# VectorE takes over four normalisations of a spiking block, g is computed ahead of its proof, and GpSimd's weight split moves

### What does this kernel compute?

```python
x = x + attn_a(layernorm(x))
x = x + moe(layernorm(x))
x = x + srwkv(layernorm(x))
x = x + moe(layernorm(x))

def lif_step(v, x_t):                 # one token
    v = v + (x_t - v) * 0.5
    s = spike(v - 1.0)                # 1.0 where v >= 1
    return v * (1.0 - s), s

def srwkv(x):                         # R, K, V = x Wr^T, x Wk^T, x Wv^T
    r, k, v = lif_scan(R), lif_scan(K), lif_scan(V)
    h = h * 0.9 + k * v;  y = r * h   # token by token
    x1 = layernorm(x + y Wo^T) * g1 + b1
    s1 = lif_scan(x1 W1^T + bias1)    # 512 hidden features
    ffn = lif_scan(s1 W2^T + bias2)
    return layernorm(x1 + ffn) * g2 + b2

def moe(x):
    for e in range(8):
        h = silu(x W1[e]) * (x W3[e])
        out += combine[:, e] * (h W2[e])
```

### Which lines change?

- `normalise` on ScalarE and the `shift` column of GpSimd's `rstd` go. z of half B, x1 of both halves and the norm in front of A2 are normalised by VectorE: `z_norm(B)` between the keep factors and the scans of `rkv_check(A)`, `x1_norm` within the segment chains, `norm_in(A2)`.
- `g_tokens` waits for the third mismatch tile (`wrong_found`) and not for `proved`; the new `g_proved` waits for the count and, if it is not zero, does g again. Its one-column matmul releases `g_ps`.
- In A2 `ffn_check(B)` moves behind the gate products of expert 4, joined with `out_check(B)`; `count_ffn`, `count_out` and `g_tokens` of half B stand together after expert 5; `features(B2)` stands after expert 7 and before A2's last `down`, and A2's last `add` moves into B2.
- GpSimd's lif2 split waits for two weighed experts of A1.
- The warmers ahead of `count_rkv(B)` wait for the last step of half B's rkv chain; other counts of warmers are changed.
- In the attention part the two bias matmuls stand in place of three warmers, ahead of the transposes; ScalarE makes the taps before the third expert split; `norm_in(A1)` comes before `residual(B)`.

```diff
@@ TensorE, attention
-                keep_warm(3)
+                pe.wait_ge(s.taps_done, 1)
+                twice_over = proj_w.unsqueeze(1).to_broadcast([P, HT, C])
+                for bank in (side1, side2):
+                    mm(bank[:, 0:HN], bias_w[:], twice_over, start=True, stop=False)
...
-                pe.wait_ge(s.taps_done, 1)
                 for h, bank in ((A, side1), (B, side2)):
-                    twice_over = proj_w.unsqueeze(1).to_broadcast([P, HT, C])
-                    mm(bank[:, 0:HN], bias_w[:], twice_over, start=True, stop=False)
                     pe.wait_ge(of_half[h].attT_done, 1)
@@ TensorE, g
+            def g_tokens(h):
+
+                pe.wait_ge(s.twice_done, 1)
+                pe.wait_ge(of_half[h].wrong_found, 3)
+                if h == B:
+                    pe.wait_ge(of_half[A].lo_done, MOES)
+                for n, j in enumerate(tiles_of(h)):
+                    where, t = side0[:, n * P:(n + 1) * P], slice(j * P, (j + 1) * P)
+                    mm(where, x1T[:, t], ident, start=True, stop=False)
+                    mm(where, d_spike[:, 0, t], twice[:], start=False, stop=True)
+
+            def g_proved(h):
 
                 no, to = check_no(BEHIND, h), of_half[h]
                 pe.wait_ge(s.wrong_read, no + 1)
...
                     lif2(h, to.redone_ps)
+                    pe.wait_ge(to.proved, BEHIND + 1)
+                    g_tokens(h)
+                mm(side2[:, 0:1], warmer[:, 0:P], warmer[:, 0:1], start=True, stop=True).then_inc(to.g_ps, 1)
@@ TensorE, the order
-            keep_warm(15, side1)
+            keep_warm(13, side1)
             z_features(B)
-            keep_warm(4)
+            keep_warm(2)
             rkv_products(B)
-            keep_warm(1)
             count_rkv(A)
...
             ffn_in(A)
+            pe.wait_ge(of_half[B].chain, scan_steps(WARM_RKV, LONG))
+            keep_warm(14)
             count_rkv(B)
-            keep_warm(4)
+            keep_warm(3)
             block_out(B)
-            keep_warm(13)
+            keep_warm(12)
             ffn_in(B)
...
-            redo_out(A)
+            g_tokens(A)
             keep_warm(3)
-            g_tokens(A)
+            g_proved(A)
...
-            mixture(A2, None, {4: lambda: count_ffn(B), (4, 1): lambda: ffn_out(B),
-                               5: lambda: count_out(B), (6, 1): lambda: redo_out(B),
-                               6: lambda: g_tokens(B)})
+            mixture(A2, None, {(4, 1): lambda: ffn_out(B),
+                               5: lambda: (count_ffn(B), count_out(B), g_tokens(B)), (6, 0): lambda: g_proved(B),
+                               7: lambda: features(B2)})
             down(A2, E - 1)
             add(A2, E - 2)
-            add(A2, E - 1)
-            features(B2)
-            mixture(B2, None, {})
+            mixture(B2, None, {(0, 0): lambda: add(A2, E - 1)})
@@ GpSimd
+            pool.wait_ge(s.weighed, 2)
             pool.wait_ge(s.lif_w_loaded, LIF_LOADS)
             st.did(g.tensor_copy(lif2_part[:, 0], lif2_f[:]))
@@ VectorE
             residual(A, side1)
+            norm_in(A1)
             residual(B, side2)
-            norm_in(A1)
...
-            rkv_check(A)
+            rkv_check(A, lambda: z_norm(B))
             rkv_b = rkv_segments(B, LONG)
-            go_on(rkv_b, 8)
+            go_on(rkv_b, 6)
             running.append(rkv_b)
             x1_stats(A)
-            go_on(rkv_b, 6)
-            go_on(rkv_b, 18)
+            go_on(rkv_b, 4)
+            x1_norm(A)
+            go_on(rkv_b, 14)
             ffn_a = ffn_segments(A, LONG)
...
-            go_on(ffn_a, 12)
+            go_on(ffn_a, 9)
             x1_stats(B)
-            go_on(ffn_a, 20)
+            go_on(ffn_a, 3)
+            x1_norm(B)
+            go_on(ffn_a, 14)
...
-            meanwhile(6)
-            meanwhile(6)
+            meanwhile(4)
+            norm_in(A2)
+            meanwhile(4)
             split_in(A2)
...
                 ffn_spikes(B)
-                ffn_check(B)
-
-            mixture(A2, None, {(3, 1): ffn_b_end, 4: lambda: out_check(B), 6: lambda: g_stats(B)})
-            x3_stats(B)
+
+            mixture(A2, None, {(3, 1): ffn_b_end, 4: lambda: (ffn_check(B), out_check(B)), 5: lambda: g_stats(B),
+                               6: lambda: x3_stats(B)})
             norm_in(B2)
```

More of the change, by code:

```diff
@@ L4 @@
 from collections import namedtuple
-LayerNorm = namedtuple("LayerNorm", "stats mv var rstd shift has_var has_rstd")
+LayerNorm = namedtuple("LayerNorm", "stats mv var rstd has_var has_rstd")
 Unit = namedtuple("Unit", "no moe half")
@@ L185, in ln_set @@
                              var=sb(name + "_var", [P, TILES]), rstd=sb(name + "_rstd", [P, TILES]),
-                             shift=sb(name + "_shift", [P, TILES]),
                              has_var=[sem(f"{name}_has_var{h}") for h in range(parts)],
@@ L250, in scaled_before, with scan_steps @@
             return sum(weighed_aside(aside) for aside in ASIDE if aside.no < u.no) + min(e, weighed_aside(u))
+        def scan_steps(warm, seg):
+            return 2 * (warm + seg) - 1
         def nothing(*_):
@@ L564, in ffn_out @@
                 lif2(h, to.lif2_ps)
-            def redo_out(h):
+            def g_tokens(h):
[8 more added lines that the diff above has]
+            def g_proved(h):
                 no, to = check_no(BEHIND, h), of_half[h]
@@ L668, in attention @@
                 last.then_inc(s.v_copied, 1)
-                for g in range(GROUPS - 1):
+                for g in range(GROUPS - 2):
                     split_experts(g)
@@ L674, in attention @@
                 last.then_inc(s.taps_done, 1)
+                split_experts(GROUPS - 2)
                 act.wait_ge(s.gate_loaded, 16)
@@ L737, in mixture @@
                     weigh(u, E - 1)
[L739 to L743, removed]
             def read_count(check, h):
@@ L776, in rkv_fill @@
                         .then_inc(to.rkv_filled, 1)
-            def x1_norm(h):
-                normalise(ln_a, x1n, lambda n, j: side1[:, n * C:(n + 1) * C], h, of_half[h].x1n_done)
             def ffn_fill(h):
@@ L815, in _ @@
             copy_sum(B1, acc)
-            normalise(ln_z, z_tok, lambda n, j: moe_out[0][:, j], B, of_half[B].z_done)
             z_features(B)
@@ L819, in _ @@
             read_count(IN_FRONT, A)
-            x1_norm(A)
             ffn_fill(A)
             read_count(IN_FRONT, B)
-            x1_norm(B)
             ffn_fill(B)
@@ L827, in _ @@
             count_behind(A)
-            normalise(ln_res[1], resn, lambda n, j: res[1][:, j], A, of_half[A].resn_done)
             features(A2)
-            mixture(A2, {(4, 0): lambda: ffn_keep(B), 4: lambda: out_fill(B), 5: lambda: count_behind(B)})
-            features(B2)
+            mixture(A2, {(4, 1): lambda: ffn_keep(B), 4: lambda: out_fill(B), 5: lambda: count_behind(B),
+                               7: lambda: features(B2)})
             mixture(B2, {(0, 0): lambda: copy_sum(A2, moe_out[1])})
@@ L854, in _, with rstd @@
             g.memset(seg_v[0][:], 0.0).then_inc(s.zeros, 1)
-            def rstd(ln, tiles, n=0, shift=False):
+            def rstd(ln, tiles, n=0):
                 part_of = slice(tiles[0], tiles[-1] + 1)
                 pool.wait_ge(ln.has_var[n], 1)
[L859 to L869, removed]
+                st.did(g.tensor_scalar(ln.var[:, part_of], ln.mv[:, part_of, 1], LN_EPS, None, ALU.add))
+                st.settle()
+                g.tensor_tensor(ln.rstd[:, part_of], ln.var[:, part_of], minus_half[:, part_of], ALU.pow)\
+                    .then_inc(ln.has_rstd[n], 1)
             def lo_experts(n):
@@ L985, in _ @@
             x2_with_bias(A)
-            rstd(ln_z, tiles_of(B), B, shift=True)
+            rstd(ln_z, tiles_of(B), B)
             prove_in_front(A)
             x2_with_bias(B)
-            rstd(ln_a, tiles_of(A), A, shift=True)
+            rstd(ln_a, tiles_of(A), A)
             prove_in_front(B)
-            rstd(ln_a, tiles_of(B), B, shift=True)
+            rstd(ln_a, tiles_of(B), B)
             prove_behind(A)
             rstd(ln_g, tiles_of(A), A)
-            rstd(ln_res[1], tiles_of(A), A, shift=True)
+            rstd(ln_res[1], tiles_of(A), A)
             prove_behind(B)
@@ L1254, in scan, with rescan @@
                                             layer.x[:, c, first:first + HN], start, ALU.mult, ALU.add)
-            def rescan(layer, h, guess=None):
+            def rescan(layer, h, guess=None, between=nothing):
                 n, kept = layer.u.shape[1], []
@@ L1261, in rescan @@
                     meanwhile()
+                between()
                 if h == B:
@@ L1293, in z_norm, with rkv_check @@
                 normalise(ln_z, lambda j: z_tok[:, j], lambda j: moe_out[0][:, j], tiles_of(h), of_half[h].z_done, h)
-            def rkv_check(h):
-                rescan(rkv, h)
+            def rkv_check(h, between=nothing):
```

(4 more changed lines are left out.)

### What did one profiled run look like?

How to read it: one execution, slowest core, us unless ns; L and a number is a source line. 1 busy time by engine, 2 the same in 40 slices (tenths; PEclk the granted TensorE clock), 3 DMA queues, 4 the chain that set the end, 5 groups by cost and what they waited for, 6 DMA issues and landing times.

```text
span 197.4 us, 3220 instructions; the slowest of 8 cores (196.7 to 197.4 us)
## 1 busy us (share of the span) xinstructions
PE 155.1 (79%) x1015; PEld 122.7 (62%) x1021; DVE 151.7 (77%) x624; ACT 68.5 (35%) x188; POOL 29.6 (15%) x66
## 2 busy tenths in 40 slices
PE   7899979999999997772006963766889699889992
PEld 2656769998999964431003432232689589689991
DVE  2686598666599999689999988989997873647662
ACT  4279033333455422227000173001345424344330
POOL 4248790000300003120000200004000000300000
PEclk9999999999999999999555799699999969999999
DMA  5898000000000000000000000000000000000000
GB/s 118 210 336 292 20 2 0 3 2 0 3 0 2 0 3 0 3 0 0 0 0 2 0 3 0 0 0 0 0 3 3 0 0 5 0 27 0 5 0 27
DMA packets 2818, 5.27 MB, mean 27 GB/s; under 512 B 368, under 2 KB 1648, under 8 KB 2672
## 3 DMA queue, kind: packets, MB, share of 16 engines
q1 hardware_dynamic: 2800, 5.06, 8.7%
HBM read 4.80 MB, written 0.26 MB: 26 GB/s over the span
## 4 chain that ended last, share of the span: by engine, by line
PE 44%; DVE 35%; ACT 8%; issue 7%; POOL 4%; POOLq 0%; DVEq 0%; ACTq 0%
PE down_bank L425 11%; DVE seg_v L1227 8%; PE down_bank L316 6%; DVE warm_u L1217 5%; DVE hidden L1158 4%; PE up_a L304 3%; PE up_b L304 2%; PE up_b L306 2%; DVE rkv_u L1217 2%; PE up_b L305 2%; ACT f_steps L790 2%; PE up_a L305 2%; PE up_a L306 2%; DVE experts_f L1253 2%; PE side L310 2%
## 5 line engine op out<-in xcount | busy, mean ns | idle before, releaser
L425 PE MATMUL down_bank<-down_w,hidden 128*128 128x128 f32 x256 | 35.3, 282 | 2.2 <-DVE acc L1173 1.1
L316 PE MATMUL down_bank<-warmer 128*128 128x512 bf16 x113 | 33.3, 431 | 2.9 <-ACT wrong_sink L749 1.4
L425 PEld LDWEIGHTS down_bank<-down_w,hidden 128*128 128x128 f32 x256 | 32.1, 196 | 3.7 <-issue 3.5
L316 PEld LDWEIGHTS down_bank<-warmer 128*128 128x128 bf16 x118 | 12.2, 108 | 17.3 <-issue 8.5
L1227 DVE SCALAR_TENSOR_TENSOR seg_v<-warm_u 128x64 f32<-128x64 f32 (+2 forms) x106 | 21.1, 212 | 1.2
L688 ACT ACTIVATE silu<-up_a 128x256 f32<-128x256 f32 x32 | 12.3, 386 | 27.4 <-PE up_a L306 22.8
L304 PE MATMUL up_a<-x_hi,experts_lo 128*128 128x256 f32 x56 | 18.8, 337 | 2.0 <-DVE hidden L1158 1.9
L488 PE MATMUL side<-mismatch,ones_b 128*1 128x256 bf16 x16 | 3.4, 324 | 21.4 <-DVE mismatch L1283 15.3
L1158 DVE TENSOR_TENSOR hidden<-silu,up_a 128x256 f32<-128x256 f32 x32 | 13.3, 417 | 7.3 <-ACT silu L688 7.2
L304 PE MATMUL up_b<-x_hi,experts_lo 128*128 128x256 f32 x64 | 18.5, 289 | 0.5 <-DVE hidden L1158 0.4
L306 PE MATMUL up_b<-x_lo,experts_hi 128*128 128x256 f32 x64 | 18.3, 285 | 0.0
(11 more groups left out here) (238 smaller groups left out, 316.0 us busy)
## 6 DMA issues: line engine op xcount, KB each, us to landing
experts_f<-in_experts SPq DMA_DIRECT2D x4, 512.0 KB, 10.3
down_w<-in_down SPq DMA_DIRECT2D x1, 1024.0 KB, 12.4
x_tok<-in_x SPq DMA_DIRECT2D x1, 256.0 KB, 3.0
attn_w<-in_attn_w SPq DMA_DIRECT2D x1, 256.0 KB, 5.0
rkvo_w<-in_rkvo SPq DMA_DIRECT2D x1, 256.0 KB, 10.0
lif_w<-in_lif_w SPq DMA_DIRECT2D x1, 256.0 KB, 10.6
lif_f<-in_lif_w SPq DMA_DIRECT2D x1, 256.0 KB, 12.3
out_x<-moe_out SPq DMA_DIRECT2D x2, 128.0 KB, 1.8
```

The source lines that it names most:

```text
L316: mm(bank[:], warmer[:, 0:P], warmer[:], start=True, stop=True)
L425: last = mm(down_bank[:, at * C:(at + 1) * C], hidden[:, e % 2, c, j * P:(j + 1) * P], down_w[:, e, c], start=(c == 0), stop=(c == CHUNKS ...
```

### How long did it take before?

| what | value |
|---|---|
| time, median of 3 runs | 201.23 us (201.19 to 201.36) |
| profiled execution, its own time | 199.15 us |
| its span, slowest of 8 cores | 197.4 us |
| TensorE busy | 155.1 us (79%) |
| VectorE busy | 151.7 us (77%) |
| ScalarE busy | 68.5 us (35%) |
| GpSimd busy | 29.6 us (15%) |
| chain that ended last: PE / DVE / ACT / issue / POOL | 44% / 35% / 8% / 7% / 4% |

### What did the forecast say?

Bounds: TensorE and the first mixture's start in front, VectorE from 91 to 118 us, handovers between checks and gate products in A2. Front 1.5, LIF part 1.6, tail 0.9: 201.2 - 4.0 = 197.2 us, range 194.9 to 199.9.

### What happened to the run time?

Run time went down by 3.2%.

The changed kernel takes 194.6 us (median of 4 runs, 194.32 to 194.93) against 201.3 us before; the ratio is 0.968, with a 95% interval of 0.9656 to 0.9705. That is 6.7 us less; 4.0 us were forecast, and the time lies 0.3 us under the range. The profiled execution alone tells less: 194.87 us after and 199.15 us before, with spans of 193.1 and 197.4 us. So 4.3 us are seen in the two traces, and 2.4 us are not. Where those are is the main question of the experiments.

What follows compares the result with a forecast made beforehand.

Steps and rivals of the forecast that it cites:

- the LIF part: LIF part ahead of A2: four handovers each about 0.6 us shorter, against four new VectorE normalisations; A2 starts 1.6 us earlier.
- the base of the sum: Whole kernel: the summed gain of 4.0 us was subtracted from 201.2 us, giving 197.2 us.
- the front: Up to A1's first products: some 0.9 us from moving GpSimd's split, plus bias matmuls and earlier norm_in(A1); 1.5 us.
- the tail: End of A2: gate products ahead of the four scans, features(B2) ahead of the last down and add; net 0.9 us.
- with TensorE held by the proof: A2's tail before the change: a gate product waited 3.03 us while the proof held TensorE.
- The other half of the front: Front: two bias matmuls, 0.60 us in the row for one, leave the projection's path; norm_in(A1) stops waiting for half B.
- The terms came with the signs that were written: LIF part: shorter handovers, new VectorE normalisations, half A's scan delayed, more of half B's scan alternated, A2 1.6 us earlier.
- The way to slower that the prediction named: A2: longer VectorE block starves TensorE, clock falls, 2.4 us of new VectorE work paid; near 203 us; slower 0.06.

### Why was the prediction right in its direction and too small?

**The main cause.** The kernel became 6.7 us faster for two reasons. The path on one core shortened: 4.3 us between the spans of the two profiled executions, of which 1.1 us lie in mixture A1, 2.1 us in the LIF part and 1.1 us between mixture A2's start and the end. And the slowest of the eight cores is late less often: in the kernel before it lies 1.7 us above the median core in the timed executions (199.2 against 197.5 us), after the change 0.6 us (192.8 against 192.25 us). The two do not add up to the whole: the median core itself won about 0.5 us more in the timed executions than in the profiled ones (5.25 against 4.8 us). With single parts undone the changed kernel took 198.0 us (A2's old order), 197.85 us (the LIF part's normalisations and warmers) and 195.7 us (GpSimd's split of the lif2 weights), so all three carry the gain, A2's order and the LIF part most.

**The step that failed: the base of the sum.** The prediction took 4.0 us of path, worked out from the rows of the profiled execution, from the timed 201.2 us, and put what a late core costs at nothing. In the two traces that sum is nearly what came: 4.3 us. Part of this is luck, as the front was put too high and the LIF part and the tail too low. But the profiled execution of the kernel before took 199.15 us, 2.1 us under its timed median, and the prediction passed over these two numbers. The traced execution had no late core (slowest 197.4 us, median 197.1 us); the timed ones had (199.2 and 197.5 us). In the trace TensorE's clock fell on some cores and not on others behind the same gap: with the granted clock at 0.50 a stretch of A2 took 15.2 us, with 1.00 it took 13.65 us, in one execution. With eight matmuls on zeros (warmers) put into that gap alone, the kernel before took 13.67 us there on all cores and 0.8 us less in all, with an interval from 0.1 to 1.6 us. So a late core's clock is shown for that part. That the rest of the 2.4 us, which the spans do not show, comes from the same thing in the LIF part is argued: stretches there differ among cores before the change (13.63 to 14.48 us to half A's g statistics) and agree after it (13.37 us), and with those warmers in A2 a core that ran at 0.50 through the last 6 us of that stretch took 15.30 us, one with 1.00 through the last 3 us took 13.66 us. Which of the edits keeps the clock up there is not settled: with the normalisations back on ScalarE and the new warmers kept, four of eight cores still took 10.0 us and more to half A's spikes, and four took 8.76 us.

**A row that was misread.** The prediction said that a gate product waited 3.03 us "with TensorE held by the proof". TensorE was not held: between 159 and 163 us it was busy without a break, at a granted clock of 0.50 and 0.68. On a core with the full clock the same wait was 1.46 us. A wait of VectorE on ScalarE on TensorE names who came last and not why TensorE was slow; the clock of that stretch had to be read beside it. In the new order the proof does matter: with g of half B computed behind it again the changed kernel took 197.0 us. Of that 0.7 us is path; the clock fell on six of eight cores.

**The front, 1.5 us forecast, about 1.0 us measured.** With GpSimd's split of the lif2 weights put back alone the changed kernel took 195.7 us, and A1 took 22.64 us in place of 21.56 us. The prediction priced this by one row, VectorE's second expert split (2.10 against 1.21 us). In the kernel before, GpSimd's split slowed the norm of half B too (1.89 us); with it put back it hit that norm (1.81 against 0.60 us) and a subtraction of two columns (1.01 against 0.16 us), and A1 was again 1.1 us longer. The Trainium skill's page "SBUF — State Buffer", section "Who interferes with whom", says that a VectorE instruction with two SBUF inputs contends with a GpSimd instruction that reads SBUF, and that a `tensor_scalar` in a 2-port mode does too; the trace agrees with that for the expert split and the subtraction (1.21 to 2.10, 0.16 to 1.01 us), and for the norm (0.60 to 1.81 us) if it runs in such a mode, which no row shows. The other half of the front, the two bias matmuls ahead of the transposes and the earlier norm of half A, brought nothing on the median core: attention to A1's x_lo took 9.95 us before and 10.07 us after. On five of eight cores what ended last there is VectorE's first expert split, behind which half A's residual stands. VectorE's timeline of the changed kernel, core 3 (10.07 us), then core 5 (9.22 us):

```profile
18.14 3.42 DVE L1032 TENSOR_TENSOR experts_lo<-experts_f,experts_hi 128x1024 fp32r<-128x1024 f32 x1
...
21.48 0.41 DVE L1092 TENSOR_TENSOR res<-side,x_plus_b 128x256 f32<-128x256 f32 x1
```

```profile
18.72 1.28 DVE L1032 TENSOR_TENSOR experts_lo<-experts_f,experts_hi 128x1024 fp32r<-128x1024 f32 x1
...
21.08 0.42 DVE L1092 TENSOR_TENSOR res<-side,x_plus_b 128x256 f32<-128x256 f32 x1 [1.08 <-PE side L383]
```

GpSimd works through its own expert splits at that time. In either kernel VectorE's split took 3.4 us on five cores and 1.2 to 1.3 us on three, and only on those three did the stretch get shorter, from 9.67 to between 9.1 and 9.2 us. The prediction read 1.21 us as the split's time "alone"; it had read one of the three, and GpSimd was at work there too. The term was taken from TensorE's path, which does not end last on most cores.

**The LIF part, 1.6 us forecast, 2.1 us measured.** The terms came with the signs that were written: x1's statistics of half A 1.1 us sooner, half B's scan longer (the stretch between the two statistics grew from 26.19 to 27.23 us), and 1.0, 0.3 and 0.7 us won back in the three stretches behind it. That half B's scan grew by the delayed scan of half A and by the steps that are alternated is argued. The four normalisations on a nearly full VectorE did not show as busy time (151.6 after, 151.7 us before).

**A2's tail, net 0.9 us forecast, 1.1 us in the traces, 3.4 us in time.** Some steps of half B's ffn chain did move into A2 and cost 1.65 us there (12.42 to 14.07 us), and the gate products in front of the checks more than paid for it. The two parts are coupled: with A2's old order the 14.06 us stayed, and with the normalisations back on ScalarE it was 12.43 us again and the next stretch 11.44 in place of 10.29 us. So the sums by place are not the worth of each edit; on cores with the full clock A2's order alone is worth 2.4 us. The rest of its 3.4 us is the clock: with the old tail in the changed kernel, four of eight cores fell to a clock of about 0.5 and lost 1.5 us. The way to slower that the prediction named, a longer VectorE block that starves TensorE until its clock falls, was what the kernel before had, with 1.74 us of TensorE idle in the checks; after the change 1.54 us of such idle time is left, and one core in eight lost 1.2 us behind it.

### What carries over to other kernels?

When the time is that of the slowest of several cores, look first whether the profiled execution's own time agrees with the timed ones; here a difference of 1% was a second mechanism, and taking the same stretch on every core found a part of it. A gap that left the clock alone on five cores cost three others 1.55 us: where VectorE must block TensorE, put TensorE's ready work, or warmers, into the gap. And a helper engine's bulk work cost whichever instruction of VectorE happened to run beside it, so price it by the stretch and not by one victim, and read a duration on more than one core.

### What did the runs show of the hardware that was not expected?

Behind one and the same gap of TensorE the clock fell to 0.50 on three of eight cores and stayed at 1.00 on five; the stretch then took 13.65 or 15.2 us, and nothing between. A VectorE subtraction of 128x2 elements took 1.01 us in place of 0.16 us while GpSimd worked through 128x512. In the front VectorE's and GpSimd's splits of 128x1024 elements begin within 0.2 us of each other, and who is slowed goes with the order: on every core of the nine traces where GpSimd began first, by 0.02 to 0.05 us, VectorE's took 3.4 us and GpSimd's 2.4 us; where VectorE began first, VectorE's took 1.2 to 1.3 us and GpSimd's 3.4 us.
